# Identity products that nobody reads, put into TensorE's idle time ahead of ten stretches

**Profiler page.** One profiled execution on the slowest core, in us unless ns is written; L12 is line 12 of the kernel. 1 busy time (PEld: TensorE's weight loads), 2 busy tenths in 40 slices (PEclk: granted clock), 3 DMA queues, 4 the chain that ended last, 5 costly groups with the idle time before them and its releaser, 6 DMA issues. The chain is left out here.

```text
span 1271.9 us, 36743 instructions
## 1 busy us (share of the span) xinstructions
PE 1164.0 (92%) x15984; PEld 868.3 (68%) x15984; DVE 762.9 (60%) x1402; ACT 625.0 (49%) x1191; POOL 241.9 (19%) x232
## 2 busy tenths in 40 slices
PE   8999997998887799999879999999999999978776
PEld 5333335876776678777757778777877889866454
DVE  2994115766754577777745656565655655556572
ACT  2997763433677444444444443444344444442361
POOL 3200001760498422222231000000100000003000
PEclk9666998999999799999989999999999999989998
DMA  5910000000000012221127300000000000042002
GB/s 118 130 12 1 1 2 2 5 2 1 2 2 1 24 43 56 55 52 41 30 59 172 76 2 3 10 10 2 2 13 7 2 3 2 2 88 47 1 1 67
DMA packets 63644, 36.40 MB, mean 29 GB/s; under 512 B 31325, under 2 KB 62109, under 8 KB 63485
## 3 DMA queue, kind: packets, MB, share of 16 engines
q1 hardware_dynamic: 63101, 32.99, 12.6%
q10 hardware_dynamic: 384, 1.07, 0.4%
HBM read 22.38 MB, written 2.21 MB: 19 GB/s over the span
## 5 line engine op out<-in xcount | busy, mean ns | idle before, releaser
L1239 PE MATMUL sp_y<-hankel,sp_ut 128*64 128x256 f16 (+1 forms) x1536 | 138.0, 272 | 0.0
L1235 PE MATMUL sp_y<-hankel,sp_late 128*64 128x258 f16 (+1 forms) x1024 | 110.8, 273 | 0.5 <-DMA sp_late<-sp_ut 0.5
L1223 PE MATMUL sp_y<-hankel,sp_ut 128*64 128x512 f16 x768 | 110.8, 380 | 0.0
L1387 DVE TENSOR_TENSOR sp_sums_lo<-sp_y,sp_sums_hi 128x512 bf16<-128x512 f32 x128 | 85.2, 687 | 42.5 <-ACT sp_sums_hi L1351 42.2
L1223 PE MATMUL sp_y<-hankel_sum,sp_ut 128*64 128x512 f16 x768 | 110.6, 380 | 0.0
L1239 PEld LDWEIGHTS sp_y<-hankel,sp_ut 128*64 128x64 f16 x1536 | 96.7, 109 | 0.2
L1351 ACT CAST sp_sums_hi<-sp_y 128x512 f16<-128x512 f32 x128 | 71.8, 588 | 48.8 <-PE sp_y L1239 48.0
L1360 ACT CAST sp_sums_hi<-sp_whole 128x512 f16<-128x512 f32 x64 | 42.9, 671 | 101.4 <-DVE sp_whole L1393 101.4
L1235 PEld LDWEIGHTS sp_y<-hankel,sp_late 128*64 128x64 f16 x1024 | 71.5, 109 | 28.0 <-DMA sp_late<-sp_ut 0.9
L1304 PE MATMUL sp_o<-sp_sums_hi,mix 128*64 128x128 f16 (+2 forms) x1024 | 87.9, 272 | 1.0 <-DVE sp_sums_lo L1396 1.0
L1393 DVE TENSOR_TENSOR sp_whole<-sp_y,sp_shared 128x512 f32<-128x512 f32 x64 | 44.2, 691 | 70.6 <-PE sp_y L1239 70.6
(11 more groups left out here) (384 smaller groups left out, 2786.2 us busy)
## 6 DMA issues: line engine op xcount, KB each, us to landing
hankel<-phi_rows SPq DMA_DIRECT2D x32, 160.0 KB, 3.1
hankel_sum<-phi_rows SPq DMA_DIRECT2D x32, 128.2 KB, 3.3
win_xt<-normed SPq DMA_DIRECT2D x64, 56.0 KB, 2.0
ex_w<-in_L_ffn_weight SPq DMA_DIRECT2D x1, 2080.0 KB
m_plus<-in_L_ffn_M_phi_plus SPq DMA_DIRECT2D x2, 1024.0 KB, 14.0
m_minus<-in_L_ffn_M_phi_minus SPq DMA_DIRECT2D x2, 1024.0 KB, 16.3
sp_late<-sp_ut SPq DMA_DIRECT2D x32, 64.0 KB, 2.1
out<-x SPq DMA_DIRECT2D x8, 256.0 KB, 3.8
```

What stands on the lines that cost most here:

```text
L1223: mm = nc.tensor.matmul(out[HALF[a], :, :], ut[g % 2][:, hu, b, s, a, :], table[:, hf, 2 * j:2 * j + 2, lo + 1 - a:lo + 1 - a + SPAN], sta ...
L1235: nc.tensor.matmul(out[HALF[a], :, 0:P + a], late[g % 2][:, piece, b, s, a, :], m.hankel[:, 0, some, 1 - a:CORNER], start=opens and piece ...
L1239: mm = nc.tensor.matmul(out[HALF[a], :, P + a:SPAN], ut[g % 2][:, hu, b, s, a, :], m.hankel[:, hf, some, CORNER:CORNER + P - a], start=Fal ...
L1387: nc.vector.tensor_tensor(summed(sums_lo, b, r), by_parity(y_ps[r]), summed(sums_hi, b, r), ALU.subtract).then_inc(y_c[r], 1)
```

**Starting point.**

| | before |
|---|---|
| time, median of 3 runs | 1280.96 us (1276.06 to 1283.73) |
| time of the profiled execution | 1273.63 us |
| its span, first to last instruction | 1271.9 us |
| mean granted TensorE clock | 0.946 |
| busy: TensorE, VectorE, ScalarE, GpSimd | 92%, 60%, 49%, 19% |

**Computes.**

```python
x = _L0_conv_ref(x, ...)                 # non-local attention over 1024 positions, + x
x = _L1_conv_ref(x, ...)                 # four line-by-line passes with a 9-tap convolution
t = _to_tokens(x)
t = t + _L2_attn_ref(_ln_t(t), ...)      # attention in a window of 32 tokens, 8 heads
t = t + _L2_ffn_ref(_ln_t(t), ...)       # 16 spectral filters, then a mix per filter
t = t + _L3_attn_ref(_ln_t(t), ...)      # linear attention
t = t + _L3_ffn_ref(_ln_t(t), ...)       # 32 experts over the 8 best tokens of each
x = _from_tokens(t, x)
```

**Modification.** A helper issues a given number of products of the 128x128 fp32 identity with itself into a piece of PSUM that nobody reads and that a later product starts afresh. No semaphore is signalled by them. Calls are put at the set-up of the non-local stage, at three points in its middle, at its end, at the beginning of both line stages, at the end of the horizontal one, at the end of each layer normalisation, in the opening of window attention, and at the beginning and end of the spectral stage.

```diff
--- before.py
+++ after.py
@@ -45,6 +45,13 @@
         return nc.alloc_semaphore(name=name)
 
     return sb, pb, sem
+
+
+
+def keep_warm(nc, m, out, count):
+
+    for n in range(count):
+        nc.tensor.matmul(out, m.ident[:, :], m.ident[:, :], start=True, stop=True, skip_group_check=True)
 
 
 
@@ -192,6 +199,7 @@
                 for im in range(QUAD):
                     mm = nc.tensor.matmul(ps[3][rows_of(im), 0:C], m.w_last[:, :], m.ident[0:C, 0:C], start=True, stop=True)
                 mm.then_inc(lt_ok, 1)
+                keep_warm(nc, m, ps[0][:, 0:P], 14)
                 pe.wait_ge(wt_c, 2)
 
                 def project(q):
@@ -311,12 +319,16 @@
                 values()
                 for s in range(1, PAIRED):
                     score(s)
+                pe.wait_ge(ex_ok, ROWS - 3)
+                keep_warm(nc, m, ps[2][:, 0:P], 4)
                 pe.wait_ge(cut_ok, 1)
                 pe.wait_ge(ex_ok, ROWS - 2)
                 turn_shift(0, 0, ps[3][:, 0:BANK])
                 turn_shift(0, 1, ps[3][:, BANK:T]).then_inc(turn_ok, 1)
+                keep_warm(nc, m, ps[2][:, 0:P], 5)
                 score_t(0)
                 score_t(1)
+                keep_warm(nc, m, y_ps[:, 0:P], 6)
                 for u in range(UNITS):
                     attend(u)
                     if u + 2 < UNITS:
@@ -331,6 +343,7 @@
                         turn_scale(u // NB)
                 output(GROUPS_Y - 1, 0)
                 output(GROUPS_Y - 1, 1)
+                keep_warm(nc, m, ring[0][:, 0:P], 9)
 
             @block.scalar
             def _(act):
@@ -493,8 +506,10 @@
         with nc.Block() as block:
             @block.tensor
             def _(pe):
+                keep_warm(nc, m, conv[1], lines.warm_before)
                 if beside is not None:
                     beside.tensor_first(pe)
+                keep_warm(nc, m, conv[1], lines.warm_behind)
                 for n in range(1, FWD + BWD + 1):
                     odd = n % 2
                     pe.wait_ge(fetch_ok, n)
@@ -519,6 +534,7 @@
                     mm.then_inc(conv_ok, 1)
                     if beside is not None:
                         beside.tensor(pe, n)
+                keep_warm(nc, m, conv[(FWD + BWD + 1) % 2], lines.warm_end)
 
             @block.vector
             def _(dve):
@@ -586,6 +602,7 @@
 class RowLines:
 
     beside_conv = True
+    warm_before, warm_behind, warm_end = 16, 8, 0
 
     def __init__(self, m):
         self.grid = m.rows
@@ -607,6 +624,7 @@
 class ColumnLines:
 
     beside_conv = False
+    warm_before, warm_behind, warm_end = 4, 4, 28
 
     def __init__(self, m):
         self.rows, self.cols, self.x = m.rows, m.cols, m.x
@@ -693,6 +711,7 @@
         scaled = [sb(f"scaled{tag}{k}", [P, 2 * TP, C]) for k in range(2)] if by_token is None else None
         centred = [pb(f"centred{tag}{k}", [P, 2 * TP, C]) for k in range(AHEAD + 1)]
         back = [pb(f"back{tag}{k}", [P, BANK]) for k in range(2)]
+        warm_ps = pb(f"warm{tag}", [P, BANK])
         cen_ok, sq_ok, var_ok, dev_ok, inv_ok, scaled_ok, back_ok, out_ok = (sem(n + tag) for n in (
             "centred_ready", "square_ready", "var_ready", "dev_ready", "inv_ready", "scaled_ready", "turned_back", "normed_ready"))
         def scaled_piece(u):
@@ -720,6 +739,8 @@
                     for j in range(TP):
                         mm = nc.tensor.transpose(back[u % 2][:, j * P:(j + 1) * P], scaled_piece(u)[:, 2 * j:2 * j + 2, :].rearrange("p a c -> p (a c)"), m.ident[:, :])
                     mm.then_inc(back_ok, 1)
+                    if u >= N - AHEAD:
+                        keep_warm(nc, m, warm_ps[:, 0:P], 5 if u < N - 1 else 8 if by_token is None else 16)
 
             @block.scalar
             def _(act):
@@ -969,8 +990,10 @@
                     attend(i)
 
                 query(0)
+                keep_warm(nc, m, o_ps, 6)
                 scores(0)
                 query(1)
+                keep_warm(nc, m, o_ps, 24)
                 for i in range(CHUNKS):
                     body(i)
                 output(LAST)
@@ -1319,6 +1342,7 @@
 
                 for part in range(len(PARTS)):
                     turn(0, part)
+                keep_warm(nc, m, y_ps[3][:, 0, 0:P], 9)
                 for g in range(G):
                     for j in range(KP):
                         for later in parts_at(g, j):
@@ -1329,6 +1353,7 @@
                             autoregressive(g)
                         near_mix(g, j)
                 far_mix(G - 1, KP - 1)
+                keep_warm(nc, m, y_ps[0][:, 0, 0:P], 26)
 
             @block.scalar
             def _(act):
```

**Forecast.** No engine was taken to limit the kernel for long where the change acts; TensorE idles and its clock then halves. Gains of 18 us less costs of 10 gave 8 us less, or 10: 1271 us, range 1261 to 1283.

**After the run.** Change in run time: +1.0%.

The changed kernel is slower: 1290.14 us (median of 16 runs, 1284.24 to 1298.66) against 1276.82 us for the kernel before (16 runs, 1269.48 to 1284.68). The ratio is 1.0102, with a 95% interval of 1.0078 to 1.0126, some 13 us. The forecast of 1271 us started from 1280.96 us, the median of three runs. The profiled execution took 1285.72 us, its span is 1284.0 us, and its mean granted clock is 0.970 where it was 0.946. TensorE is busy for 1198.4 us instead of 1164.0: the 243 fillers are 486 records.

The account below looks back on a forecast made before the run.

Parts of the forecast that it names:

- The mechanism: In the openings of stages: TensorE, once it no longer idles, keeps 2.4 GHz instead of 1.2.
- the gains: Work at the low clock as stages open, where TensorE is the one waited for: 18 us won back in sum.
- Centring: At 409 and 1123 us: each could shrink by 3.3 us, counted 2 each because VectorE paces those stages afterwards.
- The start of the filters: Start of the filters, busy for 5.45 us at half clock: gains 2.4 us.
- Window attention's opening: Around 440 us: 6.1 us at the low clock, worth 3.0; projections and scores ahead of it give 2.5 more.
- Linear attention: In linear attention: 8.07 us of work at the low clock, gaining 2.5 us.
- The costs: Fillers outlasting the idle times, with the block change, at several places: 10 us lost in sum.
- The price of a filler: On TensorE: about 0.21 us each at the full clock, with 0.29 as an upper bound.
- the passages out of the normalisations: Ends of the normalisations: 16 fillers last 3.4 us where 2.2 were idle; the last normalisation falls under a rest of 1.
- The edges of stages: 28 fillers last 5.9 us where 4.8 were idle, 26 last 5.5 where 3.4 were idle; entered with some 5 us.
- The rival with 1291 us: Fillers overrun the idle times and the clock drops all the same, leaving 10 us of cost; slower by over 0.5%: 0.10.

**Why the prediction was wrong.**

**The outcome and its main cause.** The change puts 243 products that nobody reads (fillers) into TensorE's idle time, so that its clock stays up. About 10 us less were forecast; the kernel became 13 us slower (1.0102, interval 1.0078 to 1.0126). The main cause is the fillers behind the last three turned tiles of the four normalisations. Alone they make the kernel take 1.0089 times as long (1.0051 to 1.0126), some 11 us, and without them the rest of the change is at 1.0026 (0.9991 to 1.0062). TensorE executes them in order, ahead of the last tiles and of the end of the block, and all engines leave a block together. In the traces, against the kernels without them, they lengthen the four passages from a normalisation to its layer by 1.3, 1.5, 0.8 and 1.9 us, 5.5 us in all (the whole change and this group alone, less the mean of the five traces without the group). With the last batch doubled the passages grew by a further 3.6, 1.8, 1.8 and 1.8 us, the full time of the added products. So about half of what this group costs is shown at its own places; where the other half is lost was not settled.

**The mechanism: right as far as the clock goes.** The forecast was that TensorE, once it no longer idles, keeps the level of 2.4 GHz in the openings of stages. It did: the granted clock rose from 0.73 to 1.00 at 200 us, from 0.62 to 1.00 at 440 us and from 0.50 to 1.00 at 656 us, and the first 32 records of a centring took 3.81 us instead of 6.71. Over all runs with a recorded clock its mean rose from 0.952 (38 runs of the kernel before) to 0.970 (16 runs), while the time rose too. The Trainium skill, page "TensorE: Matmul & The Clock Gate", section "What's actually happening", says that the throttled level is the default and that activity releases it; the trace agrees, by the three stretches at 200, 440 and 656 us.

**The step that failed first: the gains.** 18 us were counted as if faster TensorE work in an opening ended the opening sooner. It mostly does not; 1.7 us are left as a gain that the traces show, in the first stage:

- Centring (counted 2 us each at 409 and 1123 us). Here is VectorE's row for the second tile, before and after:

```profile
413.66 0.69 DVE L744 TENSOR_REDUCE varw<-squarew 128x8 f32<-128x512 f32 x1 [1.02 <-ACT squarew L731]
```

```profile
412.05 0.69 DVE L765 TENSOR_REDUCE varw<-squarew 128x8 f32<-128x512 f32 x1 [0.21 <-ACT squarew L752]
```

  VectorE waits 0.8 us less for it, and from there to the last reciprocal it takes the same 11.0 us in both traces, as in all the others: it sets the pace from the second tile on. The first tile too is 0.9 us faster. Against these 1.7 us stand the 28 fillers at the end of the stage before, which let the block begin 2.7 us later in relation to the work before. In sum the stretch from the last line to the second tile grew by 1.0 us in every trace with the 28, and the one at 1123 us by 1.2 us with the 26 behind the filters.
- The start of the filters (2.4 us). TensorE's wait there for the tokens that are moved by DMA, before and after (the list of waits: in total, times, longest):

```profile
PE sp_y L1235 <- DMA sp_late<-sp_ut: 0.5, 1, 0.5
```

```profile
PE sp_y L1258 <- DMA sp_late<-sp_ut: 2.5, 1, 2.5
```

  The faster products only reached the DMA's end earlier: the first product that needs the moved tokens began 7.55 us after VectorE's first work of the stage in the kernel before, and 7.54 us after it in the kernel with doubled batches, whose wait was 2.1 us. The half clock had been hidden behind the DMA. The longer wait can even cost: in the changed kernel, and with the normalisations' fillers alone (wait 3.5 us), the clock was low right behind it (0.79 from 672 to 680 us in both), and the stretch to 690 us was 2.0 and 2.7 us longer than before.
- Window attention's opening (3.0 and 2.5 us). From 431 to 455 us the four traces with the 6 and 24 fillers in this opening are on average 1.1 us shorter than the kernel before, and the three other traces without them are 1.9 us shorter; so nothing was won.
- Linear attention (2.5 us). The passage into it is 2.8 us shorter in two kernels that have no fillers there, as the clock happened to stay up; with the fillers behind the normalisation it is 0.8 us shorter. Here a faster opening did pay, and the fillers in front of it took most of that back.
- Only the first stage gained: its end came 3.2 us earlier on average in the four kernels with its fillers, and 1.5 us in the four without, the kernel before among them; 1.7 us can be put down to the fillers.

**The costs.** The price of a filler was right: 0.21 us forecast, 0.22 measured. For the passages out of the normalisations about 2 us were entered (1.2 for the 16, and part of a rest of 1 for the others); they cost 5.5. The mistake was to set one batch against one idle time in front of the next work. In the fourth normalisation, entered under the rest, the last eight products took 1.95 us where 0.93 us had been idle, and five more stood between two tiles that were 0.83 us apart. The edges of stages were entered with some 5 us and measure some 4 by the traces (1.2 before the vertical lines, 1.2 behind the horizontal ones, 1.9 behind the filters, nothing clear at 310 us, where the horizontal ones begin); the kernel with the edges' fillers alone timed at 1.0012 (0.9989 to 1.0035), so in the time this cost is not shown.

**The rival with 1291 us** (fillers overrun and the clock drops all the same, so that only the costs remain) came out near the time, and about half of it is what happened: the fillers overran, and the clock did not drop where they stand. That its number fits is in part luck, as some 5 of the 13 us were lost at places that it does not name.

**What stays open.** 5.5 and some 4 us less 1.7 are about 8 of the 13 us. The rest lies in other stretches and varies from trace to trace. In window attention between 442 and 639 us the traces without the normalisations' fillers are 9.5, 0.2, -0.1 and 3.4 us longer than the kernel before, those with them 3.3, 6.5 and 8.3. The means differ by 2.8 us, but the ranges overlap. The length follows the low clock: 22 us of it in the two traces that lost 9.5 and 8.3, of which only one has the normalisations' fillers, and none in the trace at -0.1. In the experts the trace with these fillers alone lost another 6.6 us, at a clock of 0.57 from 1240 to 1252 us, and the changed kernel's 1.6. Over whole runs these fillers do not add to the low clock, as the mean granted clock is 0.970 with them (16 runs) and 0.968 in the change without them (10 runs), though the time differs by some 10 us; whether they move the drops, and the times in which TensorE stands still without a visible reason, to places where these cost more was not settled. Nor was it tested whether the mere length of the program matters: the page's queue for instructions moved 127 packets in the kernel before and 131 in the changed one. With the doubled batches 9 us were added at their places, while the whole time rose by less than that against the changed kernel (ratios 1.0120 and 1.0102, intervals of 0.4% and 0.2% to either side); this was not resolved either.

**What to carry to other kernels.**

A filler is in-order work: its price is the time by which it ends after the next real instruction was ready, and at the end of a block all engines pay it. Before the clock is bought back, look in each stretch at which engine or transfer sets the pace; work at half clock that ends ahead of VectorE or of a DMA is free, and making it faster turns it into a wait. A batch that is repeated has to fit the shortest of the gaps that it is put into, so read each gap by itself (0.77 us and 0.18 us for two tiles in a row) and not as a sum over the stage.

**What the runs showed of the hardware.**

Where the clock falls is not a fixed property of a stage. Three kernels have no filler inside the first stage and so run the code of the kernel before in it; yet in their traces it ended 1.5, 2.7 and 1.9 us earlier: the clock was back at 1.00 by 111 or 112 us in them, and at 115 us in the kernel before. From run to run the mean clock of the kernel before lay between 0.936 and 0.964. In the kernel before the level fell at 439 us and not again before 654; with fillers in the first stage alone it fell at 463.5, 610.3 and 630.7 us, in window attention, whose code is the same in both. The Trainium skill, page "TensorE: Matmul & The Clock Gate", section "What's actually happening", says that what watches the activity runs free and is not reset when a kernel starts. The different times in the same code fit that, though no run here isolates it. A low stretch that one profile shows is therefore a sample, and a sum built on it counts gains that the average run may not have to give.

In window attention TensorE stands still again and again, mostly some 18 us apart, in the middle of a run of products, for 0.3 to 2.4 us, with nothing in the profile that it waits for. The three longest, of 2.41, 2.25 and 2.13 us in three kernels, each ended at the low clock, which then lasted 6.8 us; behind one of 1.97 us it stayed up.
